# Three routed parts of 5, 6 and 5 groups instead of two of 7 and 9, and the sums of squares sent round on SyncE's queue

**Profiler page.** The page is one execution under the profiler, slowest core; times in us unless marked ns, Lnnn a source line. Parts: engine busy times, 40 slices in busy tenths (PEclk is TensorE's granted clock), DMA queues, the critical chain, the costliest instruction groups (busy, mean ns, idle before and its releaser), DMA issues.

```text
span 725.9 us, 19246 instructions
## 1 busy us (share of the span) xinstructions
PE 634.2 (87%) x6893; PEld 544.9 (75%) x6893; DVE 549.4 (76%) x1070; ACT 506.3 (70%) x1015; POOL 429.7 (59%) x350
## 2 busy tenths in 40 slices
PE   6849999999997698899999806999999999999862
PEld 4527676767765587789999705999999999999852
DVE  1438898888886479968888703889999989999663
ACT  1836787656554676878888704888888888888750
POOL 1421212121266777888868871688888068888883
PEclk9969999999988799999999957999999999999995
DMA  9754646421111111134444312454444232222222
GB/s 347 211 123 124 204 134 205 141 86 44 47 27 28 37 43 33 41 98 130 130 121 125 87 44 83 117 131 126 131 124 129 64 104 53 61 64 50 62 57 53
DMA packets 95617, 72.95 MB, mean 100 GB/s; under 512 B 20387, under 2 KB 90723, under 8 KB 95270
## 3 DMA queue, kind: packets, MB, share of 16 engines
q1 hardware_dynamic: 73664, 53.75, 25.2%
q0 software_dynamic: 20704, 16.95, 9.6%
q10 hardware_dynamic: 1158, 1.02, 0.4%
HBM read 38.15 MB, written 33.26 MB: 98 GB/s over the span
## 4 chain that ended last, share of the span: by engine, by line
POOL 38%; PE 30%; issue 12%; DVE 12%; DMA 5%; ACT 1%; ACTq 1%; POOLq 0%; DVEq 0%
POOL x_slots L490 21%; POOL rows_all L499 15%; DVE flow L1061 4%; PE y_ps L559 3%; PE pre_ps L699 3%; PE pre_ps L697 3%; PE y_ps L713 3%; PE pre_ps L698 3%; PE y_ps L711 3%; PE y_ps L712 3%; PE pre_ps L634 2%; DMA gatew<-in_gatew 2%; PE xp_ps L622 2%; DVE st L1024 1%; PE xp_ps L726 1%
## 5 line engine op out<-in xcount | busy, mean ns | idle before, releaser
L924 ACT ACTIVATE flow<-pre_ps,b,down 128x256 f32<-128x256 f32 (+1 forms) x576 | 276.6, 560 | 35.6 <-DVE flow L1246 15.7
L499 POOL DMA_INDIRECT rows_all<-y_slots,pos x128 | 199.3, 1557 | 79.5 <-DMA y_slots<-flow 41.1
L711 PE MATMUL y_ps<-whi,flow 128*128 (+1 forms) x1152 | 208.3, 224 | 13.7 <-DVE flow L1246 13.7
L490 POOL DMA_INDIRECT x_slots<-rows_all,pos x128 | 180.1, 1407 | 52.4 <-issue 44.3
L712 PE MATMUL y_ps<-wlo,flow 128*128 (+1 forms) x1152 | 206.4, 222 | 0.0
L713 PE MATMUL y_ps<-whi,flow 128*128 (+1 forms) x1152 | 206.2, 222 | 0.0
L1246 DVE SCALAR_TENSOR_TENSOR flow<-flow,up 128x1024 f16<-128x1024 f32 (+1 forms) x144 | 182.3, 1266 | 0.4
L1239 DVE TENSOR_SCALAR flow<-flow,up 128x1024 f16<-128x1024 f32 (+1 forms) x144 | 117.2, 814 | 48.6 <-ACT flow L924 31.4
L711 PEld LDWEIGHTS y_ps<-whi,flow 128*128 128x128 f16 (+1 forms) x1152 | 135.1, 117 | 20.2 <-DVE flow L1246 15.7
L712 PEld LDWEIGHTS y_ps<-wlo,flow 128*128 128x128 f16 (+1 forms) x1152 | 135.3, 117 | 0.9
L713 PEld LDWEIGHTS y_ps<-whi,flow 128*128 128x128 f16 (+1 forms) x1152 | 135.2, 117 | 0.0
(11 more groups left out here) (178 smaller groups left out, 1109.5 us busy)
## 6 DMA issues: line engine op xcount, KB each, us to landing
x_slots<-zeros SPq DMA_DIRECT2D x40, 256.0 KB, 5.0
xr_in<-x_slots SPq DMA_DIRECT2D x80, 128.0 KB
y_slots<-flow SPq DMA_DIRECT2D x80, 128.0 KB, 2.4
flow<-in_x SPq DMA_DIRECT2D x8, 750.0 KB, 5.2
h_all<-in_x SPq DMA_DIRECT2D x12, 375.0 KB, 4.6
out<-h_all SPq DMA_DIRECT2D x16, 250.0 KB
rows_all<-in_rw SPq DMA_DIRECT2D x1, 2048.0 KB, 12.6
x_slots<-rows_all,pos POOLq DMA_INDIRECT x128, 3.1
```

The source lines that it names most:

```text
L490: nc.gpsimd.indirect_dma_start(x_slots[h], bass.IndirectOffsetOnAxis(ap=pos[0:T, b, k:k + 1], axis=0), rows_all[0:T, b, :], None).then_inc ...
L499: nc.gpsimd.indirect_dma_start(gat[0:T, g % GBUF, b, k, :], None, y_slots[h], bass.IndirectOffsetOnAxis(ap=pos[0:T, g * GROUP + b, k:k + 1 ...
L711: nc.tensor.matmul(dsts[t], h, hi, start=first and f == 0, stop=False)
L924: last = nc.scalar.activation(gel[:, par, f * TILE:f * TILE + n], pre_ps[:, par, f // 2, (f % 2) * TILE:(f % 2) * TILE + n], ACT.Gelu, bia ...
```

**Old kernel.**

| what | before |
|---|---|
| median of 3 runs | 724.37 us (722.71 to 725.32) |
| the profiled execution: time, span | 727.74 us, 725.9 us |
| TensorE matmul busy | 634.2 us (87%) |
| VectorE, ScalarE busy | 549.4 us (76%), 506.3 us (70%) |
| GpSimd busy | 429.7 us (59%) |
| GpSimd in the chain of waits that ended last | 38% (TensorE 30%) |
| scatters and gathers, busy on GpSimd | 180.1 us in 128, 199.3 us in 128 |

**Reference program.**

```python
def reference(x, ...):
    # tokens: CONTEXT_LEN 3, SUBSAMPLING 3: x (64, 375, 128) -> h (64, 125, 128)
    h = _L0_tok_ref(x, L0_tok_weight, L0_tok_bias)
    h = h + _L0_attn_ref(_layernorm(h, axis=-1), ...)
    h = h + _L0_ffn_ref(_layernorm(h, axis=-1), ...)
    return h

def _L0_attn_ref(x, Wk, bk, Wq, bq, Wv, bv, Wp, bp):
    ...
    k = _rotate(k, cos, sin)
    q = _rotate(q, cos, sin)
    wei = jnp.einsum('btc,bsc->bts', k, q) * Cx ** (-0.5)
    mask = jnp.tril(jnp.ones((Tx, Tx), dtype=bool))
    wei = jnp.where(mask, wei, -jnp.inf)
    wei = jax.nn.softplus(wei)
    out = wei @ v
    out = out @ Wp + bp
    return out

def _L0_ffn_ref(x, gate_w, gate_b, sw1, sb1, sw2, sb2, rw1, rb1, rw2, rb2):
    B, S, D, F, E, NS, K = (2, 512, 128, 512, 8, 2, 2)
    b, s, d = x.shape
    t = x.reshape(-1, d)
    T = t.shape[0]
    hs = jax.nn.gelu(jnp.einsum('td,nfd->ntf', t, sw1) + sb1[:, None, :], approximate=False)
    shared = jnp.einsum('ntf,ndf->td', hs, sw2) + sb2.sum(axis=0)
    logits = t @ gate_w.T + gate_b
    probs = jax.nn.softmax(logits, axis=-1)
    top_v, top_i = jax.lax.top_k(probs, K)
    cw = jnp.zeros_like(probs).at[jnp.arange(T)[:, None], top_i].add(top_v)
    hr = jax.nn.gelu(jnp.einsum('td,efd->etf', t, rw1) + rb1[:, None, :], approximate=False)
    oe = jnp.einsum('etf,edf->etd', hr, rw2) + rb2[:, None, :]
    routed = jnp.einsum('etd,te->td', oe, cw)
    return (shared + routed).reshape(b, s, d)
```

**Change tried.** The groups are divided into three parts of 5, 6 and 5, with 28, 32 and 28 tiles. The first two parts are routed on VectorE between the steps of attention (from steps 7 and 13, two of the old phases joined in the first step), the third between the first feed-forward units, as the second was. GpSimd starts the scatters at step 9 instead of 12, one there and five in each step after, instead of two and six. Gathers are issued part by part. The sums of squares of the weights, which are stored to DRAM and loaded back spread over all partitions, are sent from SyncE's queue, behind the loads of input groups 3 and 4, instead of from GpSimd's, and GpSimd adds them up one step later.

```diff
@@ -28,10 +28,13 @@
 GT = GROUP * T
 TILE = 256
 SUB = TILE // P
-PART_GROUPS = (7, 9)
+PART_GROUPS = (5, 6, 5)
+PARTS = len(PART_GROUPS)
+PART_FIRST = [sum(PART_GROUPS[:h]) for h in range(PARTS + 1)]
 PART_B = [n * GROUP for n in PART_GROUPS]
 PART_TILES = [(n * T * TOP + E * (TILE - 1)) // TILE for n in PART_B]
 PART_TILES = [n + n % 2 for n in PART_TILES]
+PART_PAIR = [sum(PART_TILES[:h]) // 2 for h in range(PARTS + 1)]
 MAXB = max(PART_B)
 PTILES = max(PART_TILES)
 NTILES = sum(PART_TILES)
@@ -60,8 +63,8 @@
 
 def build(nc, d, out):
     squares = [nc.dram_tensor(f"squares{n}", [P, w], F32).ap() for n, w in enumerate((1, 3))]
-    x_slots = [nc.dram_tensor(f"x_slots{h}", [PART_TILES[h] * TILE, 2 * D], F16).ap() for h in range(2)]
-    y_slots = [nc.dram_tensor(f"y_slots{h}", [PART_TILES[h] * TILE, D], F32).ap() for h in range(2)]
+    x_slots = [nc.dram_tensor(f"x_slots{h}", [PART_TILES[h] * TILE, 2 * D], F16).ap() for h in range(PARTS)]
+    y_slots = [nc.dram_tensor(f"y_slots{h}", [PART_TILES[h] * TILE, D], F32).ap() for h in range(PARTS)]
 
     with ExitStack() as ctx:
         def sb(name, shape, dt):
@@ -94,9 +97,8 @@
 
         def rank_banks(h):
             n = PART_B[h] * E
-            if h == 0:
-                return t2_ps[0:T, 0:n], t2_ps[0:T, n:2 * n]
-            return s_ps[0:T, 0:n], t1_ps[0:T, 0:n]
+            bank = t2_ps if h < PARTS - 1 else t1_ps
+            return bank[0:T, 0:n], bank[0:T, n:2 * n]
 
         wt = sb("wt", [P, CTX, D], F32)
         wmat = sb("wmat", [P, 6, D], F32)
@@ -216,7 +218,7 @@
         s_bias_chain, s_bias = sem("bias_chain"), sem("bias_parts_done")
         s_w32 = [sem(f"w{n + 1}_loaded") for n in range(2)]
         s_const = sem("consts_set")
-        s_zero = [sem(f"part{h}_zeroed") for h in range(2)]
+        s_zero = [sem(f"part{h}_zeroed") for h in range(PARTS)]
         s_sqg, s_sq, s_sqsum = sem("gate_squares"), sem("weight_squares"), sem("squares_chain")
         s_folded = sem("bias_rows_known")
         s_sh2 = sem("ln2_shift")
@@ -242,7 +244,7 @@
         s_rank, s_rank_read = sem("rank_products"), sem("ranks_read")
         s_routed, s_tiles = sem("slots_known"), sem("tile_experts_known")
         s_chosen = sem("experts_chosen")
-        s_scat = [sem(f"part{h}_scattered") for h in range(2)]
+        s_scat = [sem(f"part{h}_scattered") for h in range(PARTS)]
         s_xr = [sem(f"tile_loaded{p}") for p in range(2)]
         s_xp = [sem(f"tile_transposed{p}") for p in range(2)]
         s_xrt = [sem(f"tile_t_stored{p}") for p in range(2)]
@@ -288,7 +290,10 @@
             return range(steps[0], steps[-1] + 1)
 
         N_FIRST, N_SETUP, N_ATT, N_ATT2 = 2, 6, 3, 4
-        RANK_STEP = PART_GROUPS[0] + 5
+        ROUTE_STEP = [n + 2 for n in PART_FIRST[1:PARTS]]
+
+        def part_of(g):
+            return sum(g >= n for n in PART_FIRST[1:PARTS])
 
         def x_columns(g, c, b):
             if g % 2 == 0:
@@ -366,29 +371,40 @@
                 eng.dma_start(dst, src).then_inc(s_setup, 16)
             eng.wait_ge(s_const, 3)
 
-            cleared = [0, 0]
+            cleared = [0] * PARTS
 
             def clear_some(n):
                 for _ in range(n):
-                    h = 0 if cleared[0] < clears[0] else 1
+                    h = next((h for h in range(PARTS - 1) if cleared[h] < clears[h]), PARTS - 1)
                     if cleared[h] < clears[h]:
                         clear(h, cleared[h])
                         cleared[h] += 1
 
+            def spread(n, src):
+                eng.dma_start(squares[n], src).then_inc(s_sqout[n], 16)
+                eng.wait_ge(s_sqout[n], 16)
+                eng.dma_start(sqrows[n], squares[n].rearrange("(o p) n -> o p n", o=1).to_broadcast([P, P, squares[n].shape[1]])
+                              ).then_inc(s_sqall[n], 16)
+
             load_x(3)
+            eng.wait_ge(s_sqg, 1)
+            spread(0, ssqg[:])
             for g in range(4, NG):
                 if g == NG - 3:
                     eng.wait_ge(s_wlo[1], WGROUPS)
                 load_x(g)
-                clear_some(5)
+                if g == 4:
+                    eng.wait_ge(s_sqsum, 4)
+                    spread(1, ssq_sum[:])
+                clear_some(6)
             assert cleared == clears
 
             def wait_scattered(h):
                 eng.wait_ge(s_scat[h], 16 * TOP * PART_B[h])
 
             def slot_rows(slots, n, par):
-                h = 0 if n * 2 < PART_TILES[0] else 1
-                return slots[h][bass.ds((n * 2 + par - h * PART_TILES[0]) * TILE, TILE), :].rearrange("(s p) n -> p s n", p=P)
+                h = sum(n >= k for k in PART_PAIR[1:PARTS])
+                return slots[h][bass.ds(((n - PART_PAIR[h]) * 2 + par) * TILE, TILE), :].rearrange("(s p) n -> p s n", p=P)
 
             def load_tile(n, par):
                 done(eng, s_xp[par], n)
@@ -400,8 +416,8 @@
 
             wait_scattered(0)
             for n in range(NTILES // 2 + 3):
-                if n == PART_TILES[0] // 2:
-                    wait_scattered(1)
+                if n in PART_PAIR[1:PARTS]:
+                    wait_scattered(PART_PAIR.index(n))
                 for par in range(2):
                     if n < NTILES // 2:
                         load_tile(n, par)
@@ -413,7 +429,7 @@
                 eng.dma_start(out[g * GROUP:(g + 1) * GROUP].rearrange("b t n -> t b n"),
                               h_all[0:T, g * GROUP:(g + 1) * GROUP, :]).then_inc(s_out, 16)
             eng.wait_ge(s_out, 16 * NG)
-            for h in range(2):
+            for h in range(PARTS):
                 eng.wait_ge(s_zero[h], 16 * clears[h])
 
 
@@ -425,11 +441,12 @@
             nc.gpsimd.memset(onesh[:], 1.0)
             nc.gpsimd.memset(ssq[:], 0.0)
             nc.gpsimd.memset(onesf[:], 1.0)
-            nc.gpsimd.memset(keep[0][:], 1.0)
-            nc.gpsimd.memset(keep[1][:], 1.0).then_inc(s_const, 1)
+            for h in range(PARTS):
+                last = nc.gpsimd.memset(keep[h][:], 1.0)
+            last.then_inc(s_const, 1)
             eng.wait_ge(s_const, 1)
-            nc.gpsimd.memset(keep[0][:, :, 0:1], 0.0)
-            nc.gpsimd.memset(keep[1][:, :, 0:1], 0.0)
+            for h in range(PARTS):
+                nc.gpsimd.memset(keep[h][:, :, 0:1], 0.0)
             nc.gpsimd.memset(zeros[:], 0.0).then_inc(s_const, 2)
             eng.wait_ge(s_const, 3)
 
@@ -451,24 +468,12 @@
                 for k in range(1, BPARTS):
                     nc.gpsimd.dma_start(bias[k:k + 1], bias_late[:, k - 1]).then_inc(s_bias, 16)
 
-            def spread(n, src):
-                nc.gpsimd.dma_start(squares[n], src).then_inc(s_sqout[n], 16)
-                eng.wait_ge(s_sqout[n], 16)
-                nc.gpsimd.dma_start(sqrows[n], squares[n].rearrange("(o p) n -> o p n", o=1).to_broadcast([P, P, squares[n].shape[1]])
-                                    ).then_inc(s_sqall[n], 16)
-
-            def spread_gate(i):
-                eng.wait_ge(s_sqg, 1)
-                spread(0, ssqg[:])
-
-            def spread_squares(i):
+            def sum_squares(i):
                 eng.wait_ge(s_sq, 2)
                 nc.gpsimd.tensor_tensor(ssq_sum[:], ssq[:, :, 0], ssq[:, :, 1], ALU.add).then_inc(s_sqsum, 1)
                 for k in range(2, 5):
                     eng.wait_ge(s_sqsum, k - 1)
                     nc.gpsimd.tensor_tensor(ssq_sum[:], ssq_sum[:], ssq[:, :, k], ALU.add).then_inc(s_sqsum, 1)
-                eng.wait_ge(s_sqsum, 4)
-                spread(1, ssq_sum[:])
 
             def rstd1(g):
                 done(eng, s_st1, g + 1)
@@ -486,13 +491,13 @@
 
             def scatter(n):
                 b, k = n // TOP, n % TOP
-                h = 0 if b < PART_B[0] else 1
+                h = part_of(b // GROUP)
                 nc.gpsimd.indirect_dma_start(
                     x_slots[h], bass.IndirectOffsetOnAxis(ap=pos[0:T, b, k:k + 1], axis=0),
                     rows_all[0:T, b, :], None).then_inc(s_scat[h], 16)
 
             def gather(g):
-                h = 0 if g < PART_GROUPS[0] else 1
+                h = part_of(g)
                 done(eng, s_comb, g - GBUF + 1)
                 for b in range(GROUP):
                     for k in range(TOP):
@@ -504,10 +509,10 @@
             def start_scatter(h):
                 eng.wait_ge(s_routed, h + 1)
                 eng.wait_ge(s_zero[h], 16 * PART_TILES[h] * TILE // CLEAR)
-                eng.wait_ge(s_xlo, sum(PART_GROUPS[:h + 1]))
-
-            first_step = PART_GROUPS[0] + 5
-            per_step = [2] + [6] * (NG - 1 - first_step)
+                eng.wait_ge(s_xlo, PART_FIRST[h + 1])
+
+            first_step = ROUTE_STEP[0] + 2
+            per_step = [1] + [5] * (NG - 1 - first_step)
 
             def scatter_some(i):
                 if i == first_step:
@@ -516,23 +521,21 @@
                 for n in range(per_step[i - first_step]):
                     scatter(before + n)
 
```

(89 more changed lines are left out.)

**Effect.** New time over old: 0.9541, so faster.

The changed kernel takes 690.99 us (688.44 to 695.1, 4 runs) against 724.85 us of the kernel before beside it: a ratio of 0.9541, 95% interval 0.9489 to 0.9593, 34 us less. The profiled execution has a span of 688.9 us, where before it was 725.9; these two differ by 37 us and not 34, as the profiled execution of the kernel before took 3 us more than the median.

The account below looks back on a forecast made before the run. TensorE was to bound the end: 253 + 76 x 5.71 = 687, plus 7 us, 694 against 726. Terms: -28 (stall) +23 (tiles) -26 (tail) -1, so -32 on span and median: 693 us, range 681 to 706.

Parts of the forecast that it names:

- TensorE's wait for the second part's scatters: TensorE's stop from about 413 to 441 us, until part 1's scatters landed and first tiles loaded, goes: -28 us.
- Eight more tiles: Expert products: rounding three parts gives 76 pairs instead of 72 at 5.71 us a pair, +23 us.
- The tail behind TensorE: End of kernel: gathers landing at 719 us, near 20 us after TensorE could be done, fall behind it: -26 us.
- 40 gathers to be left at the last store: After the routed tiles 40 gathers instead of 72 are left, ending near 665 us, so TensorE bounds the end.
- The sums: Start: GpSimd no longer stands 13.4 us behind the sums' round trips; 10 counted, as loads still bind part.
- The strongest case to slower: Attention scatters delay reciprocal roots 4 us a step, sums hold input loads back 8 us: 728 us; slower 0.03.
- The other half of that case: Attention: five scatters in each of seven steps hold up reciprocal roots VectorE waits for, 4 us a step.
- Extra routing and scatters in attention: Attention: routing for 44 blocks instead of 28, some 6 us on VectorE; scatters from step 9, perhaps 3 more.
- the start as a whole: Extra routing and scatters in attention against the saved waits for the sums: nearly cancel, -1 us.

**Why the time fell by 34 us, and where the forecast of 693 us was right by two errors.**

The forecast was a fall of 32 us to 693, with TensorE setting the end; measured were 691 and that end. The 2 us between them are luck, as the parts of the sum show below. The main cause is the division into three parts, which takes away two waits of the second part; the move of the sums is the smaller cause. With three parts and the sums left on GpSimd the kernel took 706.5 us, 19.1 less than the kernel before beside it (725.7); with two parts and the sums on SyncE's queue it took 712.1, 13.6 less.

**TensorE's wait for the second part's scatters: forecast -28 us, right.** The kernel before waited 27.8 us for the first load of part 1 (us in total, times, longest):

```profile
PE xp_ps L726 <- DMA xr_in<-x_slots: 27.8, 1, 27.8
```

With two parts and only the sums moved TensorE still waited 23.4 us; with three parts it never waits. What removed it is the finer wait and not the earlier start of the scatters: with the early scatters kept but the tiles of part 1 held until all of them had landed, TensorE stood still for 41.8 us and the time went to 737.1 us (22.8 of the 41.8 come from the first part being four pairs shorter than in the kernel before, an estimate at 5.71 us a pair). The finer wait has room: part 1's last scatter is issued at 341.9 us and its first tile is loaded at 370.0. The stop costs some 2 us more than its length (25.3 against 23.4 in the account at the end of this section): behind it TensorE is granted the lower of its two clock levels, 1.2 GHz instead of 2.4 (window of the kernel before: us of TensorE, its weight loads, VectorE, ScalarE, GpSimd; then granted clock, DMA share, GB/s):

```profile
441.98:444.90 2.92, 2.92 (x16) 2.21 (x17) 1.68 (x2) 1.46 (x3) 0.00 (x0) 0.50 0.61 177
```

**Eight more tiles: forecast +23 us; right for TensorE, too much for the end.** 88 outputs of tiles take 249.0 us from first to last, at 5.71 us a pair. But with 80 tiles in three parts the kernel took 681.1 us, only 10 less. Behind the products stands GpSimd with 256 indirect transfers in almost one row (4 us between the last scatter and the first gather), and the last gather is issued at 669.0 us with 88 tiles and at 669.5 with 80. From the last gather to the end it is 10.2 us, so the gathers alone would allow 679; the changed kernel's 688.9 is only 10 us above this second limit.

**The tail behind TensorE: forecast -26 us, wrong; it was -14.** The step that failed is when TensorE could have been done in the kernel before. The last gather lands there at 719 us; the text of the forecast puts TensorE "near 20 us" ahead of that, its sum 26, which is 693. It took 28 pairs as finished at the stop, all ten shared ones and part 0's 18. But the transposes of loaded tiles run two pairs ahead of the products that finish a pair: at the stop 32 of part 0's 36 tile outputs were out, and of the 28 x 16 = 448 products of one line 424 had been done, 26.5 pairs:

```profile
L713 PE MATMUL y_ps<-whi,flow x424: 219/219/314, 252.9 to 413.9; 128*128 x88, 128*125 128x128 f16 x54
```

```profile
L1256 DVE SCALAR_TENSOR_TENSOR flow<-y_ps,yscale,b x32: 464/472/480, 323.3 to 412.5; 128x256 f32<-128x256 f32 x32
```

So 45.5 pairs and not 44 were left, 260 us from 442.0, which gives 702, not 693 (an estimate at 5.71 us a pair); what the gathers really held up was 9.5 us in the last shared pairs (133.5 us from the last tile output to the last product before, 124.0 after) and 4.8 us behind the last product (13.2 before, 8.4 after). VectorE's waits for gathers in the kernel before, of which none is left after:

```profile
DVE h_all L1271 <- DMA rows_all<-y_slots,pos: 16.4, 4, 5.0
```

That late gathers do cost this is shown by holding them: with 88 instead of 58 left behind the last store VectorE waited 40.5 us for them in 11 places and the kernel took 726.6 us.

The forecast also took 40 gathers to be left at the last store, those of part 2. There were 58: GpSimd comes from the scatters with no time to spare and was 18 gathers of part 1 behind. That they still hide, the last issued at 669.0 us against 665 forecast, may owe something to the scatters, which no run tests by itself: the last was issued at 420.2 us, where the forecast had them complete near 445.

**The sums: forecast -10 us, mechanism right, too small.** The 13.4 us of GpSimd's waits were taken as partly hidden. Put back, they cost 15.5 us of the time, and moved alone in the two-part kernel they gave 13.6: the whole of both waits. GpSimd stood between VectorE's moments and the reciprocal roots of two groups at the start; with the sums on GpSimd TensorE waited 6.4 and 5.4 us there for VectorE's and ScalarE's part of the same groups. The strongest case to slower had the sums holding back the input loads on SyncE's queue by 8 us. They wait there, 10.2 and 2.0 us for the first transfers to land and 7.4 for GpSimd's addition, but TensorE's wait for its first input is the same in both, 5.7 us with the sums on GpSimd and 5.8 on SyncE, and it waits for no later one. The other half of that case, scatters that hold up the reciprocal roots by 4 us a step, did not come: between 100 and 260 us VectorE waits for such a root once, 1.5 us, before and after.

**Extra routing and scatters in attention: forecast +9 us, it was +5 or somewhat more.** With the sums on SyncE's queue the last attention product starts at 225.7 us with two parts and at 230.8 with three; with the sums on GpSimd it is 239.5 and 245.1. The four kernels with three parts, the sums on SyncE and the same work up to there lie between 230.7 and 234.5, so up to 4 us of this is not settled.

**Missed: the first ten shared pairs, -7 to -11 us.** From the last attention product to the first tile output it is 87.5 us with two parts and 76.7 with three, the sums on SyncE in both; with the sums on GpSimd it is 83.8 and 77.2. This work was not named in the forecast. The last part is routed there, on a VectorE that is 97% busy (9.7 to 9.8 us in each of three stretches of 10 us in the kernel before). One choice of the routing operations as they stand before, with 36 sequences in the last part, and after, with 20:

```profile
L1161 DVE TENSOR_TENSOR chosen<-work 125x288 bf16<-125x288 f32 x1 | 1.4, 1405 | 0.0
...
L1158 DVE TENSOR_TENSOR work<-work,counts_const 125x288 f32<-125x288 f32 x1 | 0.5, 459 | 0.0
```

```profile
L1166 DVE TENSOR_TENSOR chosen<-work 125x160 bf16<-125x160 f32 x1 | 0.9, 867 | 0.0
...
L1163 DVE TENSOR_TENSOR work<-work,counts_const 125x160 f32<-125x160 f32 x1 | 0.3, 324 | 0.0
```

TensorE's waits for VectorE there fell from 5.3 to 1.7 us, and its wait for the first tiles of part 0, 4.3 us with two parts and the sums moved, went away, as those scatters are done earlier. The share of each of the two was not separated.

The account between the two-part kernel with the sums moved (span 711.3) and the changed one (688.9) closes: attention +5.1, first shared pairs -10.9, tiles -2.5 (which is 22.8 for four pairs more less 25.3, the stall and the slower products behind it), last shared pairs -9.2, behind the last product -4.9, in all -22.4. The forecast's tail was 12 us too good, the start as a whole 15 us too poor (-1 us to the first tile output against the measured -15.8); that the total came out within 2 us is the meeting of these two, and luck.

**What to carry to other kernels.**

When a stage hands over in batches, look at what stands behind the last arrival of each batch: splitting in three took away 25 us of stall and 14 us of tail, for 23 us of padding that TensorE had to multiply, of which only 10 us could be had back by dropping the padding (and with it the room that some inputs need), as the next limit stood 10 us behind. Before a sum is taken from a stop in a pipeline, count the finished instructions up to it in the trace instead of taking the loop's index; the stages ahead of the wait and those behind it are at different iterations. And a small round trip through DRAM on an engine that others wait for at the start of a pipeline cost its whole length here, 13 to 15 us; on a queue with nothing urgent behind it, it cost nothing that the stages show.

**What the hardware showed.**

The pace of GpSimd's indirect transfers depends on VectorE. With all other engines stopped (part 1's loads held), 18 scatters are issued in 25.1 us, 1.48 us apart; beside the expert products, 11 in 19.2 us, 1.92 apart. Both are the same instruction, on the same rows:

```profile
L496 POOL DMA_INDIRECT x_slots<-rows_all,pos x18: 1170/1175/1177, 384.9 to 410.0; - x18
```

```profile
L496 POOL DMA_INDIRECT x_slots<-rows_all,pos x11: 1228/1622/1986, 340.2 to 359.4; - x11
```

TensorE, ScalarE and VectorE stopped together there, and with them other DMA traffic. The kernel with part 1's gathers held tells them apart, since VectorE alone pauses in places. The window of one gather, 1.19 us from its start to its end (us of TensorE, its weight loads, VectorE, ScalarE, GpSimd; granted clock, DMA share, GB/s):

```profile
571.63:572.82 1.19, 1.19 (x25) 1.19 (x23) 0.00 (x0) 1.19 (x4) 1.19 (x1) 1.00 0.55 143
```

TensorE and ScalarE work all the while and the DMA engines are 55% busy; only VectorE does nothing, and the gather is as short as any. In the seven traces 34 scatters and gathers met no instruction of VectorE in their first 1.17 us while TensorE or ScalarE worked for at least 0.3 of them, and every one took 1.17 to 1.19 us.

The Trainium skill, "SBUF — State Buffer", section "SBUF: two separate sides", says that VectorE, in its two-port modes or with two inputs in SBUF, and GpSimd take turns at a shared pair of ports, one of them holding it for a whole instruction, and that GpSimd needs it to write the descriptors of its own transfers. The rows agree that it is VectorE that slows them; that it does so through this lock, no run here shows. The second limit of this kernel, 256 transfers in a row, moves with it: at 1.48 us instead of 1.9 the 128 gathers would take some 55 us less (an estimate from these two paces, with VectorE silent throughout).

The round trips themselves were longer than their size tells, and they went with the load of the DMA engines. On GpSimd's queue 512 bytes stored to DRAM and waited for took 8.1 us and three times that 5.3, with the DMA engines 52 and 64% busy; on SyncE's queue it was 10.2 us at 61% and 2.0 us at 3%. The Trainium skill, "DMA: Bandwidth & Descriptors", section "Anatomy of one DMA — SWDGE (gpsimd) path", gives about 2 us as the fixed cost of a transfer issued by GpSimd; neither of the two on GpSimd's queue comes near it, and the only one of the four that does is the one on SyncE's queue that met almost no other traffic.
